# GpSimd's order in two stages of an attention kernel: where the small variance instructions stand

## The diff under test

In the key stage, `deviations` for batches 2 to 15 runs one iteration later, behind the first two halvings of the iteration in which ScalarE normalises that batch, and no longer at the end of the iteration before. In the query stage the sixteen calls for two tiles each become three calls, for 14, 14 and 4 tiles; the buffer for the variance grows to hold all tiles.

```diff
                 halve(0, 0)
                 halve(0, 1)
+                if 2 <= it < BATCH:
+                    deviations(it, par)
                 halve(1, 0)
...
                 halve(1, 1)
-                if inside(it + 1, BATCH):
-                    deviations(it + 1, 1 - par)
+                if it == 0:
+                    deviations(1, 1)
...
-        ve = t.sb("ve", [P, JT])
+        ve = t.sb("ve", [P, TILES])
...
+        DEVIATIONS = ((0, 14), (14, 28), (28, TILES))
...
-                if par == 0 and inside(pair - 3, BATCH):
-                    deviations(pair - 3)
-
-            def deviations(b):
-
-                pool.wait_ge(x1_agg, (b + 1) * JT)
-                wait_free(pool, x1_deviation, b, depth=1)
-                nc.gpsimd.tensor_scalar(ve[:], w["mv1"][:, b * JT:(b + 1) * JT, 1], EPS_LN_ATTN, None, ADD).then_inc(x1_variance, 1)
-                pool.wait_ge(x1_variance, b + 1)
-                nc.gpsimd.tensor_tensor(w["rs1"][:, b * JT:(b + 1) * JT], ve[:], w["mhalf"][:, 0:JT], ALU.pow).then_inc(x1_deviation, 1)
+                for k, (_, stop) in enumerate(DEVIATIONS):
+                    if it == stop + 4:
+                        deviations(k)
+
+            def deviations(k):
+
+                group = slice(*DEVIATIONS[k])
+                pool.wait_ge(x1_agg, DEVIATIONS[k][1])
+                nc.gpsimd.tensor_scalar(ve[:, group], w["mv1"][:, group, 1], EPS_LN_ATTN, None, ADD).then_inc(x1_variance, 1)
+                pool.wait_ge(x1_variance, k + 1)
+                nc.gpsimd.tensor_tensor(w["rs1"][:, group], ve[:, group], w["mhalf"][:, 0:group.stop - group.start], ALU.pow).then_inc(x1_deviation, 1)
```

## What the kernel has to compute

```python
h = _layernorm(x, axis=-1) * (1 + ca) + sa
q, k, v = einsum(h, Wq), einsum(h, Wk), einsum(h, Wv)   # 16 heads of 64
kf = exp(k @ proj - |k|^2/2 - max over the batch) + EPS # key features
kv = einsum('bnhm,bnhd->bhmd', kf, v)
qf = exp(q @ proj - |q|^2/2 - max per token and head) + EPS
attn = (qf @ kv) / (qf @ sum(kf))
out1 = _layernorm(h + attn @ Wo)                        # then an ELU network,
...                                                     # and a product-key expert layer
```

## The kernel as it stood

| what | value |
|---|---|
| busy, PE / DVE / ACT / POOL | 610.7 / 520.0 / 380.9 / 458.9 us |
| POOL L999 (halving, query stage), idle before it | 21.4 us, of which 11.4 for ACT's square |
| DVE L373 (sum of halved squares, key stage), idle before it | 19.8 us, of which 19.2 for POOL's halving |
| POOL L516 (halving, key stage), idle before it | 33.5 us, of which 32.7 for ACT's square |
| POOL power, 128x2 / 128x3, in a later stage | 697 / 852 ns (lowest and median of six) |

### Its profile

How to read it: one execution, slowest core, us unless ns; L and a number is a source line. 1 busy time by engine, 2 the same in 40 slices (tenths; PEclk the granted TensorE clock), 3 DMA queues, 4 the chain that set the end, 5 groups by cost and what they waited for, 6 DMA issues and landing times. The chain is left out here.

```text
span 698.8 us, 12826 instructions; the slowest of 8 cores (692.3 to 699.1 us)
## 1 busy us (share of the span) xinstructions
PE 610.7 (87%) x4103; PEld 474.8 (68%) x4103; DVE 520.0 (74%) x1489; ACT 380.9 (55%) x736; POOL 458.9 (66%) x564
## 2 busy tenths in 40 slices
PE   5999899999997899999999999759999988846667
PEld 5755565555545687888778787749899977514567
DVE  3777777777745898888898888637888762589964
ACT  3676667667653556556565556436677743123321
POOL 3366756665643889999999999712777541347770
PEclk9999999999999999999999999968999999655555
DMA  8200000000002111111111110040000000000000
GB/s 220 77 1 1 2 0 2 2 0 1 2 0 65 32 30 33 61 31 31 31 52 42 31 32 31 1 136 1 1 1 1 2 1 1 1 0 1 5 5 9
DMA packets 12438, 17.13 MB, mean 25 GB/s; under 512 B 1954, under 2 KB 9044, under 8 KB 12244
## 3 DMA queue, kind: packets, MB, share of 16 engines
q1 hardware_dynamic: 12372, 16.32, 8.2%
HBM read 15.92 MB, written 0.33 MB: 23 GB/s over the span
## 5 line engine op out<-in xcount | busy, mean ns | idle before, releaser
L1007 POOL TENSOR_TENSOR qry_weigh<-qry_qf,qry_ksb 128x512 f32<-128x512 f32 x64 | 96.6, 1510 | 0.2 <-POOL qry_wsum L1011 0.2
L1052 ACT ACTIVATE qry_qf<-qry_qf 128x512 f32<-128x512 f32 x64 | 40.2, 628 | 86.6 <-DVE qry_qf L940 86.6
L516 POOL TENSOR_TENSOR key_half<-key_sq 128x256 f32<-128x256 f32 x64 | 46.3, 729 | 33.5 <-ACT key_sq L751 32.7
L1158 PEld LDWEIGHTS qry_pO<-w_G,qry_qnT 128*128 128x128 f32 x512 | 63.5, 196 | 6.8 <-ACT qry_qnT L1076 4.3
L1158 PE MATMUL qry_pO<-w_G,qry_qnT 128*128 128x128 f32 x512 | 64.2, 280 | 3.6 <-ACT qry_qnT L1076 3.6
L1011 POOL TENSOR_TENSOR qry_wsum<-qry_weigh 128x256 f32<-128x256 f32 x64 | 60.7, 948 | 5.0
L652 PE MATMUL key_pG<-key_arg,w_h 128*128 128x512 f32 x128 | 61.7, 607 | 1.7 <-ACT key_arg L757 1.7
L999 POOL TENSOR_TENSOR qry_shift<-qry_sq 128x256 f32<-128x256 f32 x64 | 47.0, 734 | 21.4 <-ACT qry_sq L1046 11.4
L366 DVE TENSOR_REDUCE key_rmax<-key_pD 128x1 f32<-128x512 f32 x64 | 43.9, 686 | 22.5 <-PE key_pD L88 22.5
L952 DVE SCALAR_TENSOR_TENSOR qry_qn<-qry_qf,qry_den 128x1024 f32<-128x1024 f32 x32 | 52.0, 1624 | 1.1
L383 DVE TENSOR_TENSOR key_arg<-key_pD,key_diag 128x512 f32<-128x512 f32 x64 | 44.2, 691 | 2.2
(11 more groups left out here) (316 smaller groups left out, 1831.4 us busy)
## 6 DMA issues: line engine op xcount, KB each, us to landing
qry_ksb<-ks_rows SPq DMA_DIRECT2D x16, 512.0 KB, 4.5
w_wq<-in_L_ffn_w_q SPq DMA_DIRECT2D x1, 1024.0 KB, 9.9
w_x<-in_L_attn_x SPq DMA_DIRECT2D x1, 768.0 KB, 11.4
w_G<-in_L_attn_Wk SPq DMA_DIRECT2D x1, 512.0 KB, 4.4
w_G<-in_L_attn_Wq SPq DMA_DIRECT2D x1, 512.0 KB, 6.7
w_G<-in_L_attn_Wv SPq DMA_DIRECT2D x1, 512.0 KB, 10.7
w_G<-in_L_attn_Wo SPq DMA_DIRECT2D x1, 512.0 KB, 12.6
w_down<-in_L_ffn_down_embed SPq DMA_DIRECT2D x1, 512.0 KB, 8.1
```

The lines of the kernel that those rows point to most:

```text
L516: nc.gpsimd.tensor_tensor(half[:, u, :, :], heads[:, :, 0:DH // 2], heads[:, :, DH // 2:DH], ADD).then_inc(sq_halved, 1)
L1007: nc.gpsimd.tensor_tensor(weigh[:, cols], qf[:, n % 3, cols], ksb[:, b % 2, cols], MUL).then_inc(weighed, 1)
L1158: last = nc.tensor.matmul(pO[:, 0, 0:D], qnT[:, p, :], kv[:, b, p, :], start=(p == 0), stop=(p == PAIRS - 1))
```

## Measured

The edit cost 3.2% of the run time.

The kernel after the change takes 723.48 us (median of 4 runs, 718.79 to 725.19) against 700.88 us before in the same session: ratio 1.0317, 95% interval 1.029 to 1.0344. The prediction was 719 us, 708 to 728.

What follows compares the result with a forecast made beforehand. The prediction took the key stage's per-batch loop of four engines, with GpSimd's third halving behind ScalarE's normalisation and square, to set the pace: 700.9 + 14 (key stage) + 3 (query period) + 2 (long powers) - 1 (absorbed), about 719 us, 708 to 728.

Steps and rivals of the forecast that it cites:

- ScalarE waits for GpSimd in front of a square that everything else needs: Key stage: normalisation starts only near 152.45, 1.4 us later; square, third halving, key sum, split and fourth halving stand behind it.
- 1.3 us per iteration in the steady part: Key stage loop: 1.3 us lost in each of nine iterations, part of about 14 us.
- Half of it in the early iterations: Key stage: early iterations lose half of 1.3 us each, as other work delays GpSimd; about 14 us with the nine others.
- The gain of the first halving: Key stage: the first halving gains 1.4 us, off the loop; it only ends a wait of VectorE early in the iteration.
- The other side, a wait absorbed ahead of the key copies: Key stage: idle time there absorbs ScalarE's wait; with query-stage GpSimd losing 1 us per pair, near 690 us; chance of faster 0.05.
- The query stage gains nothing from fewer powers: Query stage: GpSimd's small powers lie where it would wait for ScalarE's square anyway, so removing them gains nothing.
- Falling back to 14.88 us per pair, 3 us: Query stage: perhaps returns to the longer period without powers, 0 to 0.5 us for each of twelve pairs, say 3 us.
- The long powers: Query stage: two powers of fourteen columns take 2.4 us each, of which 1 to 2 us shows; 2 us together.

## Review

### Why the prediction was right, and which of its terms were not

- **Main cause: ScalarE waits for GpSimd in front of a square that everything else needs.** The prediction said that the normalisation of a batch, which had found its deviations ready, would now stand about 1.4 us for them, and that the third square, third halving, key sum, split and fourth halving stand behind it in one loop. It came so. The wait is 1.51 us in the iteration looked at, and on core 4 24.4 us over the kernel against 2.7 us before. The key stage's edit alone took 722.08 us against 701.09. With the normalisation moved behind the square, and GpSimd's order left as in the change, the kernel took 698.79 us; with the deviations put one halving earlier, so that they end before ScalarE needs them, and the normalisation left in front of the square, 695.96 us. That settles it: neither the deviations' own time on GpSimd nor their making in the same iteration makes the kernel slower, only the wait.
- **1.3 us per iteration in the steady part: right.** VectorE takes a maximum over each of the sixteen batches. The eight intervals between the sixth and the fourteenth of these maxima grew from 11.33 to 12.64 us in the mean: 10.4 us together.
- **"Half of it in the early iterations", 14 us in all: too small.** The key stage grew by 18.0 us on core 4, a core whose TensorE clock did not fall. Three early iterations, in which GpSimd has extra work at the end, grew by 1.1 to 1.2 us each and not by 0.65. The opening up to the first maximum, which the sum left out, grew by 1.8 us and the interval behind it by 0.9 us; of the three intervals that are left two grew by 0.5 and 0.8 us and the last not at all.
- **The gain of the first halving "is not on this loop": not quite.** With the deviations one halving earlier, where they neither hold up the first halving nor make ScalarE wait, the stretch from the first to the sixteenth maximum took 168.3 us against 172.6 before. So something of the kernel before was on the loop (every second iteration took 0.6 us longer), and the change lost more by the wait than the net 18 us. That the held-up first halving was the cause was not tested by itself.
- **The other side, a wait absorbed ahead of the key copies: absorbed there, and still paid.** ScalarE's idle time before these copies of TensorE's product fell from 44.6 to 16.1 us on core 4. The iteration grew all the same, as the halvings and VectorE wait for the square and not for the copies.
- **The query stage gains nothing from fewer powers: right.** The prediction said that GpSimd's small powers lay in time that it would otherwise spend waiting for ScalarE's square. Without them a pair of tiles took 14.35 us as before, with a wait of 1.09 us in their place.
- **Falling back to 14.88 us per pair, 3 us: wrong.** This step took a single stretch of core 4, 250.05 to 264.93, for the period without a power. It is not that: it ends behind the first small power, which starts at 264.23, and its length is not that of the stage. On core 0 of the same execution the same stretch took 14.37 us (250.03 to 264.40), and on core 4 VectorE's instructions came 14.34 us apart in it (250.04 to 264.38). A single pair of 14.87 us turned up just so on core 4 with only the query stage's edit (252.46 to 267.33), where no small power is left, and the pairs around it took 14.4 us. What makes one pair longer on some cores stays open. The price of this step is zero.
- **The long powers: their length nearly, their cost too high.** The estimate was 2.4 us each, measured 2.61; a straight line through its own two durations, 0.70 us for two columns and 0.85 for three, gives 2.5 at fourteen. The prediction let 2 us of both show; 0.95 us of the first showed, the second lies where the stage runs out and showed nothing, and the last power, for four tiles instead of two, took 1.02 us instead of 0.70. The query stage's edit alone took 703.65 against 701.09 us, 2.5 us more; of this more than half is not accounted for by marks, and goes with a lower clock on the slowest core.
- **Not foreseen: a slower TensorE clock in the opening.** From the first to the sixteenth maximum the cores without it took 188.9 us and the three with it 193.9 us: 5 us on three of eight cores, one of them the slowest. In three of the four runs the slowest core's granted clock, as a mean over the run, was 0.905 to 0.908; in the fourth, at 718.79 us, no core was under 0.916. So the forecast of 719 fits the kernel where the clock held in the opening, and fits it in part by luck: there 3 us for a step that did not happen stood in for 4 us missing from the key stage, and the 5 us of the clock were in no term.

The Trainium skill (Perfetto Trace Analysis, section "GPSIMD Engine Instruction") advises to time GpSimd by the spacing of starts and not by durations. The trace agrees: the durations of the four small instructions add up to 1.36 us (0.22, 0.71, 0.24, 0.19), but from the first start to the last end it is 1.61 us (128.74 to 130.35), and it is this that ScalarE waited for.

### What to carry to other kernels

Before a small instruction is moved later, look for its reader, and for what the reader's queue holds behind it: here 1.6 us of an engine with time to spare cost 18 us on a core whose clock held, and 23 us in the kernel's time, because a 0.9 us normalisation stood ahead of a square that the whole loop waits for. Moving the producer one instruction earlier, or the reader behind the square, made the cost vanish. And an engine that looks full (GpSimd in the query stage) may still have its gaps just where the work to be removed lies: read what ended the idle time around it, and take a stage's period from several intervals and more than one core, and not from a single stretch.

### What the runs showed of the hardware that was not expected

TensorE's granted clock fell to its lower level, 1.2 GHz, for more than 10 us in the opening on cores 2, 3 and 6 of the profiled run after, and stayed at 2.4 GHz on the other five, with the same program. From 20 to 50 us on core 2 (windows; columns are busy time and count of PE, PEld, DVE, ACT, POOL, then clock, DMA share, GB/s):

```profile
20.00:30.00 10.00, 8.14 (x42) 6.15 (x41) 6.15 (x11) 4.68 (x11) 4.29 (x8) 0.85 0.16 34
30.00:40.00 10.00, 10.00 (x41) 8.18 (x41) 3.55 (x11) 4.09 (x9) 0.73 (x1) 0.50 0.01 2
40.00:50.00 10.00, 9.53 (x41) 5.78 (x40) 5.92 (x11) 5.56 (x11) 6.37 (x10) 0.97 0.01 2
```

The timeline of PE on the same core has two waits just ahead of it:

```profile
24.91 0.63 PE L581 MATMUL key_pG<-w_ident,w_G 128*128 128x128 f32 x4 [1.31 <-DVE w_WqP_low L312]
...
26.80 0.97 PE L581 MATMUL key_pG<-w_ident,w_G 128*128 128x128 f32 x4 [0.56 <-DVE w_WqP_low L312]
```

VectorE's first two maxima over a batch lie 18.48 us apart on core 2 and 13.45 on core 4: 5.0 us for the clock. With the key stage's edit alone two cores (2 and 6) fell to 0.50 between 30 and 40 us, and a third, core 5, had 0.85 from 20 to 30 and 0.98 from 30 to 40 us, which cost it 1.3 us (14.74 us between the two maxima). Before the change the first wait was 0.18 us on core 4, and no core's clock fell in the opening of that profiled run; with the deviations one halving earlier it was 0.17 us and none fell there; with the normalisation moved it was 0.94 us and none fell there. The Trainium skill (TensorE: Matmul & The Clock Gate, Part 1, "What's actually happening") says that a gate sets the clock by how busy the engine has been recently. The order of events agrees with that, but that these waits caused the fall was not tried by itself; core 4 after had the same waits (1.31 and 0.56 us) at a full clock.

GpSimd's 128x512 product took 2.26 us where VectorE's long product `qry_qn` (L955) started 0.2 us ahead of it (312.47 and 312.69 on core 0), and 1.26 to 1.30 us elsewhere in the stage. Where GpSimd's product started first (305.21, VectorE's at 305.66), it took 1.28 us and VectorE's 1.91 instead of 1.34. The Trainium skill (SBUF — State Buffer, "Who interferes with whom") says that of a VectorE instruction with two SBUF inputs and a GpSimd instruction that reads SBUF, the second to start waits for the first. The 1.0 us more is most of the 1.12 us for which the first still ran (its end at 313.81). This was the same before and after, and so is no part of the difference.
